# The order of ScalarE's activations in the tile loop of a decoder layer

### What is the reference?

```python
proj = einsum('bsd,od->bso', rmsnorm(x), in_proj_w)
gate, hBC, dt = split(proj)                    # 8192, 8192 + 2*1024, 128 columns
hid, B, C = split(silu(causal_conv(hBC)))      # a convolution with 4 taps
M = einsum('bcihn,bcjhn->bcijh', Ch, Bh) * L   # L: exponentials of differences of sums of A*dt
y = M @ (hid*dt) + off-diagonal terms + D*hid
y = rmsnorm_by_group(y * silu(gate)) * gnorm_w
out = residual + einsum('bso,do->bsd', y, out_proj_w)
```

### Which lines change?

In slot 0, B's activation moves ahead of the four exponentials, and the first tap of tile 0 comes right behind them, ahead of C's activation; it leaves the front of slot 1. In slots 1 and 5 the activation of the values moves ahead of that of the gate and of a weight cast. The work itself is the same.

```diff
+LATE_TAPS = (1, 5)
 ...
                 if at.new and s == 0:
                     tap_b(g)
-                elif one:
+                elif one and s != 1:
                     tap_hid(*one)
 ...
                 if three:
                     scale_wo(*three)
-                if one:
+                if one and s not in LATE_TAPS:
+                    silu_gate(*one)
+                if one and s in LATE_TAPS:
+                    silu_hid(*one)
                     silu_gate(*one)
                 if at.new and not (last and 2 * s + 4 >= HV):
                     split_hi(g, 2 * s + 4)
-                if one:
+                if one and s not in LATE_TAPS:
                     silu_hid(*one)
 ...
             def back(at, last=False):
                 s, g = at.s, at.g
                 if at.new and s == 0:
+                    silu_bc(g, 0)
                     for u in range(4):
                         exps(g, u)
-                    silu_bc(g, 0)
+                    tap_hid(g, 0)
                     silu_bc(g, 1)
```

### What did one profiled run look like?

How to read it: one execution, slowest core, us unless ns; L and a number is a source line. 1 busy time by engine, 2 the same in 40 slices (tenths; PEclk the granted TensorE clock), 3 DMA queues, 4 the chain that set the end, 5 groups by cost and what they waited for, 6 DMA issues and landing times. The chain is left out here.

```text
span 1035.9 us, 19058 instructions
## 1 busy us (share of the span) xinstructions
PE 971.9 (94%) x5858; PEld 724.6 (70%) x5858; DVE 829.4 (80%) x1341; ACT 620.1 (60%) x1067; POOL 486.8 (47%) x365
## 2 busy tenths in 40 slices
PE   5589999999999999999999999999999799998997
PEld 4467877878787878778787877888876133336876
DVE  6998979989897997989799888989755777746454
ACT  4587677585757757575866667576632256672320
POOL 1045635644563655465456545545663025563321
PEclk9899999999999999999999999999999689999999
DMA  5555444434443444435344434445202434420001
GB/s 185 175 182 171 148 129 138 155 128 135 147 167 124 139 160 134 141 122 174 113 150 151 162 115 149 142 142 225 72 11 88 102 108 128 128 83 0 2 1 41
DMA packets 44369, 128.52 MB, mean 124 GB/s; under 512 B 6864, under 2 KB 9520, under 8 KB 43184
## 3 DMA queue, kind: packets, MB, share of 16 engines
q1 hardware_dynamic: 44336, 128.11, 37.7%
HBM read 123.40 MB, written 4.59 MB: 124 GB/s over the span
## 5 line engine op out<-in xcount | busy, mean ns | idle before, releaser
L359 POOL TENSOR_TENSOR y_tmp<-y_tmp,gate 128x512 f32<-128x512 f32 x64 | 130.3, 2036 | 222.4 <-DVE y_tmp L698 222.4
L889 PE MATMUL proj_ps<-h_hi,w_hi 128*128 128x512 f32 x568 | 229.9, 405 | 0.6 <-DVE w_lo L649 0.6
L659 DVE SCALAR_TENSOR_TENSOR conv_acc<-proj_ps,conv_w,conv_acc 128x510 f32<-128x510 f32 (+2 forms) x237 | 176.6, 745 | 61.5 <-ACT conv_acc L434 38.0
L889 PE MATMUL proj_ps<-h_hi,w_lo 128*128 128x512 f32 x568 | 222.3, 391 | 0.0
L889 PE MATMUL proj_ps<-h_lo,w_hi 128*128 128x512 f32 x568 | 222.0, 391 | 0.0
L434 ACT ACTIVATE conv_acc<-proj_ps,conv_b,conv_w 128x512 f32<-128x512 f32 x79 | 61.4, 777 | 161.7 <-PE proj_ps L889 161.3
L649 DVE TENSOR_TENSOR w_lo<-w_raw,w_hi 128x512 fp32r<-128x512 f32 x144 | 136.4, 969 | 13.0 <-ACT w_hi L426 13.0
L889 PEld LDWEIGHTS proj_ps<-h_hi,w_lo 128*128 128x128 f32 x568 | 106.9, 188 | 24.0
L889 PEld LDWEIGHTS proj_ps<-h_hi,w_hi 128*128 128x128 f32 x568 | 107.0, 188 | 22.9 <-issue 1.2
L889 PEld LDWEIGHTS proj_ps<-h_lo,w_hi 128*128 128x128 f32 x568 | 107.3, 189 | 20.2
L352 POOL TENSOR_TENSOR off_mat<-off_mat,cb_off 128x512 f32<-128x512 f32 x64 | 82.8, 1294 | 60.6 <-DVE cb_off L725 60.6
(11 more groups left out here) (278 smaller groups left out, 1730.9 us busy)
## 6 DMA issues: line engine op xcount, KB each, us to landing
w_raw<-in_w_main SPq DMA_DIRECT2D x72, 512.0 KB, 3.3
m_mat<-acs_rows SPq DMA_DIRECT2D x64, 512.0 KB, 5.1
wo_raw<-in_w_out SPq DMA_DIRECT2D x32, 512.0 KB, 3.3
off_mat<-exp_acs SPq DMA_DIRECT2D x64, 256.0 KB, 4.2
w<-in_w SPq DMA_DIRECT2D x6, 1024.0 KB, 5.3
early_space<-in_ctxT SPq DMA_DIRECT2D x1, 2048.0 KB, 8.8
k_parts_d<-k_parts SPq DMA_DIRECT2D x6, 256.0 KB, 2.9
k_st<-k_parts_d SPq DMA_DIRECT2D x8, 192.0 KB, 4.6
```

Source lines behind the costliest of these rows:

```text
L359: nc.gpsimd.tensor_tensor(y_tmp[:, u % 2, :], y_tmp[:, u % 2, :], gate[:, u % 2, :], ALU.mult).then_inc(gated, 1)
L659: ins = nc.vector.scalar_tensor_tensor(acc[:, :, k:], src[:, :, :SEQ - k], conv_w[:, col, KC - 1 - k], acc[:, :, k:], ALU.mult, ALU.add)
L889: ins = nc.tensor.matmul(ps[:], w[:, n % WR, k, :], h[:, k, :], start=k == 0 and i == 0, stop=k == KD - 1 and i == 2)
```

### How fast was the old version?

| | before |
|---|---|
| median of 3 executions | 1037.15 us (1036.95 to 1037.44) |
| profiled execution, own time | 1037.66 us |
| span in the profile | 1035.9 us |
| busy TensorE, VectorE, ScalarE, GpSimd | 971.9, 829.4, 620.1, 486.8 us |
| TensorE busy between 150 and 700 us (inside the loop) | 538.23 of 550 us, granted clock 1.00 |
| start of TensorE's products of tile 0 in slot 2 of the group looked at | 330.91 us |

### What was expected?

The prediction took TensorE to bound the tile loop. Gains of 6.8 us in slot 5 and 6.0 us in slot 1, 12.8 us, less 2.8 us coming back, gave 10.0 us: 1027.2 us, range 1023.3 to 1032.5.

### What happened to the run time?

The kernel now needs 0.69% more time.

| | before | changed |
|---|---|---|
| median | 1037.05 us (1035.06 to 1037.44, 4 runs) | 1043.38 us (1042.39 to 1046.81, 4 runs) |
| ratio | | 1.0069, 95% interval 1.0045 to 1.0092 |
| span of the profiled execution | 1035.9 us | 1045.0 us (its own time 1046.81 us) |

The kernel became slower by 0.7%. The prediction was 1027.2 us.

What follows compares the result with a forecast made beforehand.

Steps and rivals of the forecast that it cites:

- TensorE bounds the loop and its one large repeated wait is for the activated values: Tile loop: TensorE is busy nearly throughout; its wait for activated values ahead of their transposes is 14.8 us in 22 waits.
- The swap takes the 0.85 us wait out of slot 5: Slot 5: the values' activation starts 1.0 us earlier and covers the wait, 8 x 0.85 = 6.8 us.
- in slot 1 the convolution starts about 2 us earlier: Slot 1: earlier convolution brings the values 0.6 to 0.9 us earlier, 7 x 0.85 = 6.0 us at most.
- the way to slower that the prediction named: B's activation adds a table load per group, 9.0 us; with VectorE's lag, about 1040 us; chance of slower 0.03.
- What comes back is 0.4 us a group: Slots 2 and 5: off-diagonal matrix wait and later weight cast together return 0.4 us per group, 7 x 0.4 = 2.8 us.
- VectorE has little slack in slots 6 to 0: After slot 5's later cast, VectorE can hardly catch up; some gain returns as a slot 1 wait, within 0.4 us per group.
- In slot 2 TensorE waits 0.2 us for the off-diagonal matrix: Slot 2: TensorE comes 0.9 us earlier, VectorE and GpSimd don't; the 0.2 us wait is within 0.4 us per group.

### Why was the prediction wrong?

The main cause of the slower time is a meeting of VectorE and GpSimd that the later weight cast brought about twice in each group of the loop. The change gains 2.0 us a group; the meeting takes back 1.7 us of it (about 12 us in all), the later cast beyond that 0.95 us, and in three of six groups a fall of TensorE's clock 1.5 us more. The steps of the prediction, one by one (a slot is the stretch in which TensorE projects one of the nine pairs of a group):

**TensorE bounds the loop and its one large repeated wait is for the activated values (14.8 us between 60 and 720 us).** Right. With the weight cast put back ahead of the gate in slots 1 and 5, the rest of the change took 1022.2 us against 1037.4 us, and the period of the loop, the time of one group, fell from 92.2 to 90.2 us.

**The swap takes the 0.85 us wait out of slot 5; in slot 1 the convolution starts about 2 us earlier, which with the swap takes out the 0.9 us.** Right in slot 5, where the wait is gone. In slot 1 it is 0.43 us, so only half of it went. Counted from the start of TensorE's slot, the convolution began at 7.04 us before, at 5.83 us in the changed kernel, and at 5.08 us with the cast put back ahead of the gate: the 2 us are there in the last, and 0.75 us of them are lost in the changed kernel, where the exponentials ahead of it start 0.75 us later (1.09 against 0.34 us behind the start of the slot). That loss goes with the meeting of the two engines told next and not with the late cast: with the meeting brought back and the cast on time it is 5.83 us too. No table load was added, so the way to slower that the prediction named, one load more in each group, did not happen.

**What comes back is 0.4 us a group, because the weight cast is 0.5 us later and VectorE follows.** This is the step that failed. That something comes back was right and the size was not. Without the late cast the change takes 2.0 us out of a group (92.2 to 90.2 us); the changed kernel's groups take 92.84 us, and 94.36 us where the clock falls, so 2.6 us and 4.2 us came back. The late cast was taken to cost VectorE its own 0.5 us; it cost 1.48 us in slot 5 (from the convolution's start to the next slot's `y_tmp`, 8.96 in place of 7.48 us) and lengthened the same instruction in slot 1. The reason is the meeting. The low part of the output weights on VectorE (`wo_lo`) used to start 0.15 us (slot 1) or 0.48 us (slot 5) before GpSimd's sum of squares and took 0.74 and 0.75 us. With the cast late it starts 0.03 to 0.04 us after the sum and takes 1.81 us in both slots. The run that brought this meeting back, with the cast on time, took 1034.0 us where the one without it took 1022.2 us: in ratios to the kernel before 0.9977 and 0.9862, about 12 us of the 21 us that lie between the best order and the changed kernel. Its period is 91.9 us, so the meeting is 1.7 us of what came back in a group. The other 9 us or so go with the late cast itself and with falls of TensorE's clock. The periods of the profiled executions split them: a group without a fall is 0.95 us longer than with the meeting alone, 5.7 us in the six groups (two of TensorE's waits are longer by 0.5 us each, the delay of the cast), and the three falls cost 1.5 us each, 4.6 us together. How many falls the other executions of the changed kernel had is not known; the profiled one was the slowest of the four.

**VectorE has little slack in slots 6 to 0, so some of slot 5's gain returns in slot 1.** Right, and stronger than said: with slot 5's swap alone, the wait in slot 1 of the next group grew from 0.89 to 1.65 us and the kernel took 1040.2 us against 1037.4 us.

**In slot 2 TensorE waits 0.2 us for the off-diagonal matrix, because TensorE comes 0.9 us earlier and VectorE and GpSimd don't.** Measured 0.27 us, but this is luck. Counted from the start of slot 1, the products in slot 2 started at 17.69 us before and at 18.81 us in the changed kernel: TensorE came 1.1 us later, not earlier, and the matrix 1.6 us later (18.56 in place of 16.96 us). Where TensorE did come 1.0 us earlier (16.65 us, with the cast ahead of the gate), the matrix came 0.56 us earlier too, at 16.40 us, and no wait is listed. What was missed is the larger wait just ahead, 0.99 us before the column sums, for `hcd`, which stands behind `wo_lo` in VectorE's list.

What the rows before could have told: `wo_lo` had two lengths in them, 0.74 to 0.75 us in slots 0, 1 and 5, and 1.76 us or a little more in slots 3, 4 and 6 to 8, where GpSimd's sum had started 0.10 to 0.18 us before it; and in slot 1 its lead on GpSimd was 0.15 us against a delay of 0.5 us. The prediction moved the starts and kept the lengths. The interference that the Trainium skill names for this pair (SBUF — State Buffer, section "SBUF: two separate sides": the first to start holds the shared ports to the end of its instruction) makes the delay a question of order: by it, a `wo_lo` that starts behind the sum waits for the sum's end. Worked out so, `wo_lo` would have ended 0.2 us later than it did, and the measured 1.06 us of delay is what the account above uses.

### What carries over to other kernels?

When a list is reordered to serve one wait, price each instruction that moves back as well, and redraw the neighbours' starts on the engines that share a resource: a lead of 0.15 us between VectorE and GpSimd is a lead that a move of 0.5 us turns round. Where an instruction has two lengths in the trace, find what it overlaps with before moving anything that sets its start. Here the same swap was worth +0.7% or -1.4% by whether a cast of 0.6 us stood in front of or behind the gate.

### What did the runs show of the hardware?

On these rows two engines that meet don't share the time: the later one is held. In slots 1 and 5 `wo_lo` (VectorE's low part of the output weights) took 0.74 or 0.75 us when it led GpSimd's sum of squares by 0.15 us or more, and 1.81 or 1.82 us when it started 0.03 to 0.04 us behind. Where it led by 0.15 us (slot 1 before the change), the sum took 1.76 in place of 1.30 us. VectorE's `hc`, which takes one input from PSUM and one from SBUF, ran beside that same sum and took 0.68 us, no longer than elsewhere (0.67 to 0.69 us).

TensorE's granted clock fell in some groups of the changed kernel, right behind the wait of 1.0 us in slot 2, and in no group of the kernel before, nor of the five experiments, from 80 to 750 us. Two stretches of the changed kernel (length, busy of TensorE, its weight loads, VectorE, ScalarE, GpSimd, then clock, DMA):

```profile
240.00:248.00 8.00, 7.74 (x47) 5.93 (x46) 5.95 (x13) 2.80 (x7) 2.25 (x2) 0.79 0.29 91
...
330.00:340.00 10.00, 8.74 (x64) 6.95 (x63) 9.35 (x18) 5.89 (x16) 3.13 (x3) 1.00 0.22 61
```

Timeline of TensorE at the fall, from 2.4 to 1.2 GHz (a product takes 0.63 in place of 0.39 us):

```profile
238.05 1.05 PE L986 MATMUL tr_ps<-ones,sq_sum 128*128 128x1 f32 x8 [0.98 <-DVE hcd L686]
...
239.96 0.40 PE L894 MATMUL proj_ps<-h_hi,w_lo 128*128 128x512 f32 x1
...
241.29 0.63 PE L894 MATMUL proj_ps<-h_hi,w_hi 128*128 128x512 f32 x1
```

The profiled execution had three such falls (from about 144, 240 and 520 us), and each of the three periods of `rstd_g` that begin beside one lasts 94.36 us or within 0.02 us of it, in place of 92.84: 1.5 us each. The wait was 0.98 us there, and 0.98 or 0.99 us in the four groups that kept their clock, the one at 332 us among them. With slots 0 and 1 alone the wait was 0.86 us and the profiled execution had no fall behind it from 80 us on. With slot 5 alone TensorE waited 1.65 us in slot 1, longer than any of these, and there was no fall either, so the length of a wait alone does not decide it. What does is not shown. The profiled execution of the changed kernel also came to the weight load of its first transposes 2.4 us later than the one before (50.4 against 48.0 us), with a clock of 0.83 from 40 to 50 us in place of 1.00. The run with slot 5 alone shows the same (50.2 us and 0.83), and the kernel before has a fall of its own a little later (0.81 from 64 to 72 us, where the changed kernel has 1.00). Why it falls earlier in some stays unexplained, and the medians, not that span, are what the verdict rests on.
